# Moving the feed-forward jobs of an attention pipeline: Gelus at places 15 and 35, frequency products over two steps

## The diff under test

fc1 is issued at places 7 to 14 of an even step and 20 to 32 of an odd one, and the Gelu follows at place 15 or 35 instead of 49. Both query-key products stand at the place behind the Gelu (16 or 36), and all four operations of their split (`split(j, n, False)`, then `True`) are done there at once; before, the products were at places 0 and 5 or 3 and 11, with the second half of each split two places later. The fc2 products were all in the odd step, places 13 to 51, with the last six pieces at places 50 and 51, just behind the Gelu; now two banks are at places 48 to 56 of the even step and two at places 0 to 18 of the odd one. proj comes earlier in an even step and one place later in an odd one, and v and its transposes move by some places. SyncE writes the parts after the second half of the rows has been spread, not before. The operations and their sizes stay.

```diff
--- before.py
+++ after.py
@@ -683,9 +683,8 @@
 LEAVE_EARLY = 2
 UNITS = HEADS * NT // 2
 SUM_LAG = 2
-SPLIT_LAG = 2
 UNIT_LEAD = 8
-ACT_TURN, DVE_TURN = 30, 51
+ACT_TURN, DVE_TURN = 6, 7
 
 
 def unit_at(place):
@@ -701,22 +700,22 @@
 DONE_AT = 1
 SPLIT_AT, INVERT_AT = 23, 25
 
-QK_AT = [[(0, 0), (1, 1)], [(0, 3), (2, 3)]]
-PROJ_AT = [[(2, 2), (3, 0)], [(1, 3), (2, 1)]]
+QK_AT = [[(4, 0), (4, 0)], [(9, 0), (9, 0)]]
+PROJ_AT = [[(0, 3), (1, 1)], [(2, 0), (2, 2)]]
 ROWS_AT, INV_AT = [(6, 1), (14, 1)], [(6, 3), (14, 3)]
 
-V_AT = [[(12, 2), (12, 2)], [(12, 2), (13, 2)]]
-V_T_AT = [[(12, 3), (12, 3)], [(15, 0), (15, 2)]]
-
-
-FC1_AT = [[(7, 1), (7, 2), (9, 0), (9, 2), (11, 3), (12, 0)],
-          [(7, 0), (7, 1), (10, 0), (10, 3), (11, 0), (11, 2)]]
-GELU_AT = [(12, 1), (12, 1)]
-
-FC2_AT = [[(3, 1), (3, 2), (3, 3)],
-          [(4, 0), (4, 3), (5, 0), (5, 1), (5, 3), (6, 0)],
-          [(7, 3), (8, 0), (8, 3), (9, 0), (9, 2), (9, 3)],
-          [(12, 2), (12, 2), (12, 2), (12, 3), (12, 3), (12, 3)]]
+V_AT = [[(14, 2), (15, 0)], [(12, 2), (13, 0)]]
+V_T_AT = [[(15, 1), (15, 3)], [(13, 2), (14, 0)]]
+
+
+FC1_AT = [[(1, 3), (2, 0), (2, 2), (2, 3), (3, 0), (3, 2)],
+          [(5, 0), (5, 2), (6, 0), (7, 0), (7, 2), (8, 0)]]
+GELU_AT = [(3, 3), (8, 3)]
+
+FC2_AT = [[(12, 0), (12, 1), (12, 2)],
+          [(12, 3), (13, 0), (13, 1), (13, 2), (13, 3), (14, 0)],
+          [(0, 0), (0, 2), (0, 3), (1, 0), (1, 2), (1, 3)],
+          [(2, 3), (3, 0), (3, 2), (3, 3), (4, 0), (4, 2)]]
 
 
 def bank_jobs(s, attn, post, prep, early, ffn):
@@ -741,9 +740,9 @@
     if post if s else ffn:
         for n, at in enumerate(FC1_AT[s]):
             add("fc1", n, at)
-    if ffn and s == 1:
-        for n, pieces in enumerate(FC2_AT):
-            for piece, at in enumerate(pieces):
+    if ffn:
+        for n in (2 * s, 2 * s + 1):
+            for piece, at in enumerate(FC2_AT[n]):
                 add("fc2", n, at, piece)
     return jobs
 
@@ -926,10 +925,10 @@
                         "(h d) n -> d h n", h=HEADS)
                     sp.dma_start(q_st[u][rows], heads(qp, 0)).then_inc(stack_in, 16)
                     sp.dma_start(k_st[u][rows], heads(kp, HEADS * KEY)).then_inc(stack_in, 16)
+                if not isinstance(k, int) or k > 0:
+                    spread(k - 1, 1 - u, 1)
                 if early:
                     write_parts(k + 1, 1 - u)
-                if not isinstance(k, int) or k > 0:
-                    spread(k - 1, 1 - u, 1)
                 spread(k, u, 0)
 
             def spread(k, u, hf):
@@ -1336,6 +1335,7 @@
                 at = slice(HALF * (n % 2), HALF * (n % 2) + HALF)
                 if kind == "qk":
                     split(j, n, False)
+                    split(j, n, True)
                     return
                 if kind == "v" and n == 0:
 
@@ -1412,9 +1412,6 @@
                         for kind, n, piece in jobs[c, h]:
                             if kind != "fc2" or piece == len(FC2_AT[n]) - 1:
                                 read_out(kind, n, j, q, s)
-                        before = divmod(HEADS * c + h - SPLIT_LAG, HEADS)
-                        if early and before in QK_AT[s]:
-                            split(j, QK_AT[s].index(before), True)
                         if attn and place in CONV_AT[hf]:
                             conv(j, hf, CONV_AT[hf].index(place))
 
```

## The computation

```python
qkv = conv1x1(x, qkv_w)                       # 4 heads, 16 for q and k, 32 for v
attn = softmax(q^T k * SCALE)                 # 1024 x 1024 per head
out = v attn^T + dwconv3x3(v, pe_w)
bf = bf + conv1x1(out, proj_w)                # "proj"
t = gelu(fc1_w bf + fc1_b)                    # 340 hidden channels
f = rfft2(t in 4x4 windows) * (cw[..., 0] + i cw[..., 1])
bf = bf + fc2_w irfft2(f) + fc2_b             # "fc2" is applied to the frequencies
```

## The kernel as it stood

| what | value |
|---|---|
| median of three runs | 4826.96 us (4825.7 to 4831.2) |
| profiled execution, its time | 4820.08 us |
| profiled execution, its span | 4818.3 us |
| PE busy | 4081.1 us (85%) |
| DVE busy | 3807.7 us (79%) |
| ACT busy | 3717.1 us (77%) |
| POOL busy | 2391.1 us (50%) |

### One profiled run, no edit

One profiled execution on the slowest core, in us unless ns is written; L12 is line 12 of the kernel. 1 busy time (PEld: TensorE's weight loads), 2 busy tenths in 40 slices (PEclk: granted clock), 3 DMA queues, 4 the chain that ended last, 5 costly groups with the idle time before them and its releaser, 6 DMA issues.

```text
span 4818.3 us, 70239 instructions
## 1 busy us (share of the span) xinstructions
PE 4081.1 (85%) x17522; PEld 1466.7 (30%) x17522; DVE 3807.7 (79%) x4863; ACT 3717.1 (77%) x6655; POOL 2391.1 (50%) x3621
## 2 busy tenths in 40 slices
PE   3797788888888888888888888888888888888887
PEld 1233222332332233233223323322332332233233
DVE  7895388888878888887888888788888878888833
ACT  1221389889888988988898898889888888988941
POOL 5400003447536644754664475466447546644764
PEclk9898799999999999999999999999999999999988
DMA  5324322212112121221212121221312122121145
GB/s 213 123 112 183 115 50 53 47 28 40 34 30 44 26 48 28 43 60 31 43 25 47 27 47 28 37 38 25 75 27 47 28 35 40 25 47 27 21 154 199
DMA packets 128904, 283.43 MB, mean 59 GB/s; under 512 B 31088, under 2 KB 37744, under 8 KB 121712
## 3 DMA queue, kind: packets, MB, share of 16 engines
q1 hardware_dynamic: 128624, 280.95, 24.3%
HBM read 189.76 MB, written 91.10 MB: 58 GB/s over the span
## 4 chain that ended last, share of the span: by engine, by line
PE 28%; issue 21%; POOL 15%; DVE 13%; ACT 10%; DVEq 1%; ACTq 0%; POOLq 0%; DMA 0%; SPq 0%
PE bank L1506 8%; POOL z L1064 6%; PE pv_ps L1538 6%; ACT max_ps L1223 5%; PE max_ps L1553 5%; POOL tmp L1064 4%; PE s_ps L1524 4%; DVE neg_max L1293 4%; ACT prob L1213 4%; PE bank L1488 3%; POOL hid L1064 3%; DVE att L1331 3%; POOL z L1116 2%; DVE hid L1383 1%; PE bank L1457 1%
## 5 line engine op out<-in xcount | busy, mean ns | idle before, releaser
L1293 DVE TENSOR_REDUCE neg_max<-max_ps 128x1 f32<-128x1024 f32 x1536 | 1867.0, 1217 | 335.7 <-PE max_ps L1553 324.7
L1213 ACT ACTIVATE prob<-s_ps 128x512 f32<-128x512 f32 x3072 | 1766.5, 625 | 397.7 <-PE s_ps L1524 392.4
L1223 ACT ACTIVATE max_ps<-max_ps,neg_max 128x1024 f32<-128x1024 f32 x1536 | 1713.9, 1116 | 90.5 <-DVE neg_max L1293 88.0
L1524 PE MATMUL s_ps<-q_st,k_st 99*128 99x512 bf16 x3072 | 1164.7, 387 | 31.7 <-DMA q_st<-rows_scratch 7.1
L1553 PE MATMUL max_ps<-k_st,q_st 96*128 96x512 bf16 x3072 | 937.0, 387 | 288.3 <-ACT max_ps L1223 264.8
L1538 PE MATMUL pv_ps<-prob,v_t 128*32 128x512 f32 x6144 | 829.6, 612 | 1.0 <-ACT prob L1213 1.0
L1116 POOL TENSOR_TENSOR z<-tmp 128x256 f32<-128x256 f32 x144 | 101.0, 727 | 1393.6 <-DVE tmp L1391 1391.7
L1524 PEld LDWEIGHTS s_ps<-q_st,k_st 99*128 99x128 bf16 x3072 | 297.0, 97 | 1050.5 <-ACT prob L1213 813.9
L1331 DVE SCALAR_TENSOR_TENSOR att<-v,w_pe,att 128x496 f32<-128x496 f32 (+3 forms) x768 | 586.2, 763 | 0.1
L1064 POOL TENSOR_TENSOR tmp<-hid 128x512 f32<-128x512 f32 (+1 forms) x288 | 328.7, 1196 | 511.1 <-ACT hid L1198 496.7
L1506 PE MATMUL bank<-z,w_fc 128*128 128x256 f32 (+3 forms) x2304 | 515.6, 359 | 50.4 <-DVE v L1359 24.8
(11 more groups left out here) (131 smaller groups left out, 3793.9 us busy)
## 6 DMA issues: line engine op xcount, KB each, us to landing
parts_scratch<-parts SPq DMA_DIRECT2D x48, 768.0 KB, 3.9
q_st<-parts_scratch SPq DMA_DIRECT2D x288, 128.0 KB, 6.7
k_st<-parts_scratch SPq DMA_DIRECT2D x288, 128.0 KB, 7.2
xa<-in_x SPq DMA_DIRECT2D x32, 1024.0 KB, 7.6
norm<-inv_scratch SPq DMA_DIRECT2D x384, 64.0 KB, 2.0
x_scratch<-xa SPq DMA_DIRECT2D x16, 1024.0 KB, 4.1
x<-x_scratch SPq DMA_DIRECT2D x12, 1024.0 KB, 5.5
fc_freq_scratch<-fc_f SPq DMA_DIRECT2D x3, 3072.0 KB, 9.9
```

The source lines that it names most:

```text
L1213: nc.scalar.activation(prob[c % 2][:, h, :], s_ps[i % 2][:], ACT.Exp).then_inc(prob_ready, 1)
L1223: nc.scalar.activation(max_ps[unit % 2][:], max_ps[unit % 2][:], ACT.Exp, bias=neg_max[:, odd, unit:unit + 1], accum_out=row_sum[:, odd, u ...
L1293: nc.vector.tensor_reduce(neg_max[:, odd, unit:unit + 1], max_ps[unit % 2][:], op=ALU.max, axis=AX.X, negate=True).then_inc(max_ready, 1)
L1524: nc.tensor.matmul(s_ps[i % 2][:], k_st[u][0:KS, h, P * m:P * m + P], q_st[u][0:KS, h, HALF * hf:HALF * hf + HALF], start=True, stop=True) ...
```

## Measured

New time over old: 1.1289, so slower.

The changed kernel takes 5452.98 us (median of four runs, 5446.84 to 5455.31) beside 4829.08 us before: 1.1289 times as long, 95% interval 1.1274 to 1.1305. That is 624 us more, some 26 us in each of 24 pairs (a pair is an even and an odd step). The forecast was 4850 us.

A forecast was written before the change was run, and what follows sets the result against it. The kernel was taken as close to ScalarE's pace, with ScalarE waiting when small products or read-outs come between score products. Terms of +3.9, +2.4 and -5.4 us net +0.9, times 24 pairs +22 us: 4850 us, range 4765 to 4925.

The forecast's parts named there:

- a net of 0.9 us a pair: Sum of the prediction's three terms per pair, +3.9, +2.4 and -5.4 us; times 24 pairs, +22 us.
- Six pieces of frequency products leave the Gelu: Six of 21 frequency-product pieces lie under a Gelu before, none after; at 0.65 us each, +3.9 us a pair.
- a 22 us stretch: Stretch with frequency products before the change: lost 5.1 us over the quiet rate, about eight pieces, 0.65 us each.
- fc1 of even steps in eight places: Even-step fc1, eight places instead of twenty: 1.9 us turn meets 1.4 us spacing, six times 0.4, +2.4 us.
- VectorE's work under the Gelus gives back 5.4 us: Query-key split moves under Gelus replacing copies, even-step fc1 leaves convolution: -5.4 us a pair, two thirds of 8 us.
- The strongest other side: VectorE, not TensorE, holds scores back; all 8 us return, products fit gaps: about 4780 us; faster by over 0.2%: 0.40.
- 8 us back: VectorE's full relief per pair: about 12 us of query-key split under the Gelus in place of about 4 of copies.
- both costs: The two slowing terms per pair: +3.9 us for frequency products leaving the Gelu, +2.4 us for crowded even-step fc1.

## Afterwards

### Why the forecast was wrong

It said slower rather than faster, 4850 us with a range of 4765 to 4925, and the kernel took 5452.98: the size was 22 us where 624 were measured. The side was right, at a chance of 0.50 against 0.40; it came from a net of 0.9 us a pair (a pair is an even and an odd step, 24 in all), whose terms did not hold, so it says nothing for the working.

The main cause is the shift of the feed-forward phases themselves, in two about equal parts. They are measured with the loops of ScalarE and VectorE closed again at places 30 and 51, where 574 us of the loss remain (5398.73 against 4825.16 us). First, the frequency products now stand at nearly every place in stretches where no Gelu covers them: leaving most of them out takes 283 us off the changed kernel and 104 us off the one before, and the gap between the two falls by 177 us, to 397. Second, GpSimd's transforms now run beside the convolutions of both steps and hold VectorE up, which holds TensorE up: leaving GpSimd's operations out takes 303 us off the changed kernel and 126 us off the one before, and the gap falls by 173 us, to 400. If the two add, which no run tried, they are 350 of the 574 us.

The steps that failed are these: the charge for the frequency products, 3.9 us a pair where 7.5 were measured; and three things put at nothing, GpSimd beside both convolutions (173 us), the closing places of the loops (54 us) and the work of TensorE that comes out from under the Gelu (about 4 us a pair). Point by point:

- **Six pieces of frequency products leave the Gelu, +3.9 us a pair.** Right in kind, mis-sized: 7.5 us a pair ((283 - 104) / 24). The forecast charged only these six of 21 pieces, at 0.65 us. That price put the whole loss of a 22 us stretch on frequency products; the stretch holds seven pieces, and two fc1 products and two of the rows besides. Leaving most of them out gains 4.3 us a pair where they stood before, some 0.29 us for each of the fifteen that no Gelu covered, and 11.8 us in the new places, some 0.56 us for each of 21; so those that never lay under a Gelu became dearer too. Nine stand in nine places, 48 to 56 of the even step: eight of these places take 13.9 us with them and 9.0 us without, at full clock.
- **fc1 of even steps in eight places, +2.4 us.** By the forecast's own figures, a turn of 1.9 us in a spacing of 1.4, six times are 3.0 us. The block of eight places with it takes 12.3 us in every version, even without GpSimd or most frequency products; the same places took 10.7 us before. The mechanism, one bank and turns closer than product and copy allow, fits, but no run isolated it.
- **VectorE's work under the Gelus gives back 5.4 us.** No run shows this gain. The forecast asked what VectorE gains under a Gelu and not what comes out from under it. Before, v products and transposes of the even step lay there; now they share its last seven places with the rows, and eight places there take 12.4 us instead of 8.3, still 12.2 without most frequency products and 12.4 without GpSimd. That is about 4 us a pair, seen in the timelines and not put back by a run. TensorE stands 4.02 us under the odd Gelu, since the second query-key product waits for VectorE, but with the two products three places apart it stood 4.21 us for lack of work and the kernel took 35 us more. With the query-key products and their split moved ahead of the convolution it took 210 us more (5608.59 against 5398.73 us); the time was lost at the new places, among proj and frequency products, and not at the Gelu.
- **Durations were taken as fixed.** A convolution step went from 763 to 886 ns, and value products from 1.06 to 1.94 us behind a stop. Neither GpSimd's new neighbour nor the clock was in the sum. The granted clock from 1000 to 4500 us fell from 0.99 to 0.91. With the loops put back it is 0.92, and without GpSimd's operations as well 0.96, so a good part of the low clock goes with them. The clock's price by itself was not found: 44 extra products a pair in the stops raised it only to 0.93 and the time to 5441.28 us.
- **The closing places of the loops were passed over.** The diff moves them to places 6 and 7. With them put back alone the changed kernel took 5398.73 us, 54 less; moved alone in the kernel before they cost 198 us (5023.24 us).
- **The strongest other side, 4780 us,** needed VectorE to be what holds the scores back, and the products to fit the gaps. They did not fit. Nor is the figure what these words give: 8 us back in each of 24 pairs at no cost would be about 4635 us; with both costs kept it is about 4786.

Some 220 of the 574 us are in neither of the two parts. The last places of the even step would make about 95 of them (4 us in 24 pairs). The rest, the stops with the lower clock and other crowded turns of the shared bank, is in the trace, but was not taken apart.

### What to carry to other kernels

When work is shifted by phases, lay out, place by place, what each in-order engine has to do at the new times, and look for stretches in which one engine is full and the others idle: totals of busy time per step hid here that the heavy work of TensorE and that of VectorE no longer overlapped. Ask of every pause of one engine which work it hides, and where that work goes when it is moved. Do not take the longest stop for the loss: count, block by block, where the pacing engine got slower. A constant that only says where a loop closes is part of the schedule: keep it out of bursts of DMA.

### What the runs showed of the hardware

- **Closing a loop beside full DMA queues.** In the kernel before with only the closing places moved, ScalarE and VectorE stood for 5.43 and 7.80 us there while operand loads filled the DMA engines (share 1.08). In the changed kernel, all idle time put to "issue" ahead of ScalarE's score Exps is 134.4 us with the loops closed at places 6 and 7 and 2.3 us with 30 and 51; VectorE keeps 53.3 us ahead of its maxima. That the instructions themselves are loaded behind the operands would fit, as the instruction queue moved five packets in a 12 us window at the stop, but was not shown.
- **VectorE beside GpSimd.** A convolution step, with two inputs in SBUF, took 934 ns with GpSimd's operations and 723 ns without, and a cast of 16 columns 653 and 174 ns, while the maximum, which reads PSUM, stayed at 1217 to 1221 ns in all kernels. The Trainium skill (SBUF — State Buffer, Who interferes with whom) says that a VectorE instruction with two SBUF inputs contends with a GpSimd instruction that reads SBUF, and that a `tensor_reduce` never does on trn2. The runs agree with both, though this maximum has no input in SBUF.
- **TensorE's clock.** Stops of 2.84, 4.02 and 4.32 us in one odd step were each followed by a stretch near 1.2 GHz (granted clock 0.51 to 0.53 over 5 to 7 us), in which value products took 1.94 instead of 1.06 us. The Trainium skill (TensorE: Matmul & The Clock Gate, HAM oscillation) describes a kernel whose waits throttle the array, so that each next piece of work starts cold; this trace agrees.
